# A two-layer model on eight cores: splitting the K and V loads of attention, merging the gate and up weight loads

## Chip, cores, metric

The kernel runs on all 8 cores of one Trainium2 chip, one batch element per core, with no exchange between them. The metric is the device time in microseconds of the slowest core.

## What is computed

Two layers over an input of 8 x 2048 x 1024, each of the form `x + a(norm(x)) + f(norm(x))`:

```
xn = layernorm(x)
x = x + selective_scan_block(xn) + complex_linear(xn)          # layer 0
xn = layernorm(x)
q, k, v = split(xn @ w_qkv)                # 16 heads of 64
attn = softmax(causal(rot(q) @ rot(k).T / 8)) @ v
gate, up = fp4(xn) @ fp4(w_gate).T, fp4(xn) @ fp4(w_up).T      # 1024 -> 2816
x = x + attn @ w_o + fp4(silu(gate) * up) @ fp4(w_down).T      # layer 1
```

`fp4` quantizes blocks of 16 numbers to a 4-bit grid times a scale and back.

## The kernel before

A core works through its 2048 tokens in four chunks of 512, c = 0 to 3; each chunk goes through both layers before the next begins. The weights of layer 1 are quantized once, ahead of the chunks, and kept in DRAM in bf16 (`wg_scr`, `wu_scr`, `wd_scr`). Rotated keys and values are kept there too (`rk_scr`, `v_scr`), so that later chunks can attend to earlier ones.

**Order and waits.** The program is written out in full by a small recorder, `KB`. Every operation goes into the list of its engine, with the names that it reads and writes, and `_emit` (L43) collects what it has to wait for: the last writer of every name it reads, and the last writer and all readers of every name it writes. Beside the names given by hand, `_auto` (L100) adds names of its own for every operand: `_keys` (L78) names each stretch of 4096 bytes of a row of the buffer that the operand touches (`GRAN`, L75). For operands in DRAM that reach over many stretches it is one name for all. `lay` turns the list into instructions. An engine carries out its list in order and stands at each wait; a DMA is issued by SP (`q="sync"`, the default) or by POOL (`q="gpsimd"`), also in the order of that engine's list, and a wait for a DMA is one for its landing.

**Attention** (L1140 to L1190). A chunk has `nkt` = 4(c+1) key tiles of 128, so 4, 8, 12 and 16. For each of 16 heads POOL issues three loads: `rqh` (the chunk's queries), `rkh` (64 x nkt*128, the head's keys) and `vh` (nkt groups of 65 columns on 128 partitions, 64 of them values in rows of 128 bytes, the last one a one for the sum of the weights). All three buffers are single. Then, for each key tile, TensorE multiplies a tile of `rkh` with `rqh` (the scores), ScalarE takes the exponential into one half of `pt_s` or `tbl`, and one tile later TensorE multiplies a tile of `vh` with it into one PSUM bank. Behind the last tile VectorE takes the reciprocal of the sum, ScalarE casts it, and a small product with `c_osq` spreads it over 64 rows. This product is in TensorE's list ahead of the next head's scores. `rkh` has 64 rows of 4096 bytes, `vh` rows of 2080 bytes.

**FFN, gate and up** (L1228 to L1297). The 2816 columns go in six passes, five of 512 and one of 256. Each pass loads its gate weights into `wg_b` over SP and its up weights into `wu_b` over POOL, in two DMAs each (input columns 0 to 3 of eight, then 4 to 7). Both buffers are single, with rows of 8192 bytes. A pass has four token tiles in two pairs; for each tile there are eight gate products and then eight up products. After a pair the quantization of the pair before it is emitted: ten passes or so on VectorE, products with the identity on TensorE, copies on ScalarE, and a store of each 128 x 128 block to `hqT_scr` over SP. So a pass's load of `wg_b` stands in SP's list behind the stores of an earlier pair. The weights of a chunk's first pass are in SP's list well ahead, behind the attention.

Of the kernel before, what the change touches and what calls it, by code (L numbers as in the profile page):

```python
# [986 lines left out]
def build_l1(kb, S, c, NCH, stage):  # L987
    ps = S["ps"]; psT16 = S["psT16"]; psT16b = S["psT16b"]; dram = S["dram"]
    cc = f"c{c}"
# [6 lines left out]
    rq_s, rkh, vh, rqh, avb = g["rq_s"], g["rkh"], g["vh"], g["rqh"], g["avb"]  # L996
# [4 lines left out]
    wg_b, wu_b = g["wg_b"], g["wu_b"]  # L1001
# [44 lines left out]
    for dc in range(8):  # L1046
        for wsec in range(3):
# [3 lines left out]
                   q="gpsimd")  # L1051
        for wsec, bank in [(0, 1), (1, 2), (2, 3)]:
            for ch in range(8):
# [4 lines left out]
                      start=(ch == 0), stop=(ch == 7))  # L1058
# [81 lines left out]
    nkt = 4 * (c + 1)  # L1140
    for h in range(NH):
        dc, rows = h // 2, (h % 2) * 64
        kb.dma(rqh[:, :], rq_s[rows:rows + 64, dc * 512:(dc + 1) * 512],
               [f"rq_{cc}_{dc}"], [f"rqh_{cc}_{h}"], q="gpsimd")
        kb.dma(rkh[:, 0:nkt * 128], dram["rk_scr"][dc][rows:rows + 64, 0:nkt * 128],
               [f"rks_c{ci}_{dc}" for ci in range(c + 1)], [f"rkh_{cc}_{h}"], q="gpsimd")
        kb.dma(vh[:, 0:nkt * 65].rearrange("p (kt e) -> p kt e", e=65)[:, :, 0:64],
               dram["v_scr"].rearrange("kt p e -> p kt e")[:, 0:nkt, h * 64:(h + 1) * 64],
               [f"vs_c{ci}_{h // 2}_{jj}" for ci in range(c + 1) for jj in range(4)],
               [f"vh_{cc}_{h}"], q="gpsimd")  # L1150
        sbanks = [4, 6, 1, 2]
        ptslots = [pt_s[:, 0:512], pt_s[:, 512:1024], tbl[:, 0:512], tbl[:, 512:1024]]
        pend_av = []
        for kt in range(nkt):
            sbk = sbanks[kt % 4]
            pts = ptslots[kt % 4]
            kb.mm(ps[sbk][:, :512], rkh[:, kt * 128:(kt + 1) * 128], rqh[:, :],
                  [f"rkh_{cc}_{h}", f"rqh_{cc}_{h}"], [f"ps_s_{cc}_{h}_{kt}", f"@ps{sbk}"])
            for fn_ in pend_av:
                fn_()  # L1160
            pend_av = []
            kb.act(pts, ps[sbk][:, :512], Act.Exp,
                   [f"ps_s_{cc}_{h}_{kt}", f"@ps{sbk}", f"shf_{cc}_{h}"],
                   [f"pt_{cc}_{h}_{kt}"], bias=shf_s[:, h:h + 1])
            if kt >= 4 * c:
                kb.tt(pts, pts, c_mask[:, (kt - 4 * c) * 512:(kt - 4 * c + 1) * 512],
                      Alu.mult, [f"pt_{cc}_{h}_{kt}", "cmask"], [f"pt_{cc}_{h}_{kt}"])
            avb_bk = 5 if h % 2 == 0 else 7
            rr_bk = 0 if h % 2 == 0 else 3
            def avfn(kt=kt, pts=pts, avb_bk=avb_bk):  # L1170
                kb.mm(ps[avb_bk][0:65, :512], vh[:, kt * 65:(kt + 1) * 65], pts,
                      [f"pt_{cc}_{h}_{kt}", f"vh_{cc}_{h}", "vh_ones"],
                      [f"ps_av_{cc}_{h}", f"@ps{avb_bk}"], start=(kt == 0), stop=(kt == nkt - 1))
            pend_av.append(avfn)
        for fn_ in pend_av:
            fn_()
        kb.recip(rcp_s[64:65, :512], ps[avb_bk][64:65, :512],
                 [f"ps_av_{cc}_{h}", f"@ps{avb_bk}"], [f"rcpf_{cc}_{h}"])
        kb.cp_s(hq_t[64:65, 0:512], rcp_s[64:65, :512], [f"rcpf_{cc}_{h}"], [f"rcpb_{cc}_{h}"])
        kb.mm(ps[rr_bk][0:64, :512], c_osq[64:65, 0:64], hq_t[64:65, 0:512],  # L1180
              [f"rcpb_{cc}_{h}", "onesq"], [f"ps_rr_{cc}_{h}", f"@ps{rr_bk}"])
        kb.cp_s(av_s[0:64, :512], ps[avb_bk][0:64, :512],
                [f"ps_av_{cc}_{h}", f"@ps{avb_bk}"], [f"avf_{cc}_{h}"])
        kb.tt(avb[:, :], av_s[0:64, :512], ps[rr_bk][0:64, :512], Alu.mult,
              [f"avf_{cc}_{h}", f"ps_rr_{cc}_{h}", f"@ps{rr_bk}"], [f"avn_{cc}_{h}"])
        kb.dma(dram["avn_scr"][h], avb[:, :], [f"avn_{cc}_{h}"], [f"avns_{cc}_{h}"])
        S["w2pump"](1)
# [11 lines left out]
    xqf_all = [f"xqf_{cc}_{dc}" for dc in range(8)]  # L1199
# [3 lines left out]
    for h in range(NH):  # L1203
        sl = h % 2
        kb.dma(avsl[sl], dram["avn_scr"][h], [f"avns_{cc}_{h}", f"avh{sl}"], [f"avh{sl}"],
               q="gpsimd")
        kb.dma(wosl[sl], dram["wo_scr"][h],
               [f"wo_scr_{h}", f"woh{sl}"], [f"woh{sl}"], q="gpsimd")
        for do in range(8):
# [3 lines left out]
                  start=(h == 0), stop=(h == NH - 1))  # L1213
# [13 lines left out]

    NS = [(i * 512, 512) for i in range(5)] + [(2560, 256)]  # L1228
    for nsi, (nso, nsw) in enumerate(NS):
        for hf in range(2):  # L1230
            kb.dma(wg_b[:, hf * 2048:(hf + 1) * 2048].rearrange("p (kc m) -> p kc m", kc=4)[:, :, 0:nsw],
                   dram["wg_scr"].rearrange("kc p m -> p kc m")[:, hf * 4:hf * 4 + 4, nso:nso + nsw],
                   [f"wqs_w_gate_{kc}_{nt}" for nt in range(22) for kc in range(4 * hf, 4 * hf + 4)]
                   + [f"wg_bh{hf}"], [f"wg_bh{hf}"])
            kb.dma(wu_b[:, hf * 2048:(hf + 1) * 2048].rearrange("p (kc m) -> p kc m", kc=4)[:, :, 0:nsw],
                   dram["wu_scr"].rearrange("kc p m -> p kc m")[:, hf * 4:hf * 4 + 4, nso:nso + nsw],
                   [f"wqs_w_up_{kc}_{nt}" for nt in range(22) for kc in range(4 * hf, 4 * hf + 4)]
                   + [f"wu_bh{hf}"], [f"wu_bh{hf}"], q="gpsimd")
        W_H = g["W_H"]
        hqb = [hq_t, bc_f[:, 128:384].bitcast(BF16)]  # L1240
        hbufs = [W_H, bufD]
        for jp in range(2):
            hb = hbufs[(2 * nsi + jp) % 2]
            for j in (2 * jp, 2 * jp + 1):
                gb, ub = (1, 2) if j % 2 == 0 else (6, 7)
                for kc in range(8):
                    kb.mm(ps[gb][:, :nsw], rq_s[:, kc * 512 + j * 128: kc * 512 + (j + 1) * 128],
                          wg_b[:, kc * 512: kc * 512 + nsw],
                          xqf_all + [f"wg_bh{kc // 4}"], [f"ps_g_{cc}_{nsi}_{j}", f"@ps{gb}", f"wg_bh{kc // 4}"],
                          start=(kc == 0), stop=(kc == 7))  # L1250
                for kc in range(8):
                    kb.mm(ps[ub][:, :nsw], rq_s[:, kc * 512 + j * 128: kc * 512 + (j + 1) * 128],
                          wu_b[:, kc * 512: kc * 512 + nsw],
                          xqf_all + [f"wu_bh{kc // 4}"], [f"ps_u_{cc}_{nsi}_{j}", f"@ps{ub}", f"wu_bh{kc // 4}"],
                          start=(kc == 0), stop=(kc == 7))
                gsb = [g_s, bc_f[:, 384:896]][j % 2]
                kb.act(gsb[:, :nsw], ps[gb][:, :nsw], Act.Silu, [f"ps_g_{cc}_{nsi}_{j}", f"@ps{gb}"],
                       [f"sig_{cc}_{nsi}_{j}"])
                kb.tt(hb[:, (j % 2) * nsw:(j % 2) * nsw + nsw], gsb[:, :nsw], ps[ub][:, :nsw],
                      Alu.mult,  # L1260
                      [f"sig_{cc}_{nsi}_{j}", f"ps_u_{cc}_{nsi}_{j}", f"@ps{ub}"], [f"hh_{cc}_{nsi}_{j}"])
            def qfn(nsi=nsi, nso=nso, nsw=nsw, jp=jp, hb=hb):
                quant_wide(hb[:, 0:2 * nsw],
                           [f"hh_{cc}_{nsi}_{2 * jp}", f"hh_{cc}_{nsi}_{2 * jp + 1}"],
                           f"hq_{cc}_{nsi}_{jp}", 2 * nsw // 16,
                           [(hq_t[:, :nsw], f"hq_{cc}_{nsi}_{2 * jp}"),
                            (bc_f[:, 128:384].bitcast(BF16)[:, :nsw], f"hq_{cc}_{nsi}_{2 * jp + 1}")])
                for j in (2 * jp, 2 * jp + 1):
                    for i in range(nsw // 128):
                        fc = (nso // 128) + i  # L1270
                        pv = psT16 if i % 2 == 0 else psT16b
                        pk = "@ps0" if i % 2 == 0 else "@ps3"
                        wslot = wtt[:, (i % 4) * 128:(i % 4 + 1) * 128]
                        kb.transp(pv[:, :], hqb[j % 2][:, i * 128:(i + 1) * 128], c_identb[:],
                                  [f"hq_{cc}_{nsi}_{j}", "ident_bf16"], [f"psT{i % 2}", pk])
                        kb.act(wslot, pv[:, :], Act.Copy, [f"psT{i % 2}", pk], [f"wtt{i % 4}"])
                        kb.dma(dram["hqT_scr"][j][fc], wslot, [f"wtt{i % 4}"], [f"hqT_{cc}_{j}_{fc}"])
            for fn_ in S.get("pend_q", []):
                fn_()
            S["pend_q"] = [qfn]  # L1280
# [5 lines left out]
    for fc in range(22):  # L1286
# [6 lines left out]
        for j in range(4):  # L1293
            for half in range(2):
# [5 lines left out]
                      start=(fc == 0), stop=(fc == 21))  # L1300
# [31 lines left out]
```

How the kernel before makes its waits and increments, by code:

```python
            def body(o):  # L194
# [5 lines left out]
                        if pe == eng and not pk and not isdma:  # L200
                            if pseq >= floor and eng != "tensor":
                                o.drain()
                                floor = seq
                            continue
                        if pk:
                            slot = pidx % self.NDMA
                            need = 16 * (pidx // self.NDMA + 1)
                            key = (pe, "q", slot)
                            if hw.get(key, -1) < need:
                                o.wait_ge(qsems[pe][slot], need)
                                hw[key] = need
                        else:
                            need = pidx + 1
                            key = (pe, "c")
                            if hw.get(key, -1) < need:
                                o.wait_ge(sems[pe], need)
                                hw[key] = need
                    if isdma:
                        _, didx = kinds[seq]
                        slot = didx % self.NDMA
                        rnd = didx // self.NDMA
                        if rnd > 0:
                            key = (eng, "q", slot)
                            need = 16 * rnd
                            if hw.get(key, -1) < need:
                                o.wait_ge(qsems[eng][slot], need)
                                hw[key] = need
                        fn(o).then_inc(qsems[eng][slot], 16)
                    else:
```

## Time and profile before

| | us |
|---|---|
| median of 2 runs (9583.1 to 9588.54) | 9585.82 |
| the profiled execution, its own time | 9584.54 |
| its span on the slowest core, core 3 | 9583.5 |
| spans of the eight cores | 9552.6 to 9583.5 |

| engine | busy us | share of the span |
|---|---|---|
| VectorE | 4220.9 | 44% |
| TensorE | 3372.8 | 35% |
| ScalarE | 1711.2 | 18% |
| GpSimd | 1667.9 | 17% |
| DMA: queue of SP, queue of POOL | | 5.9%, 5.0% of 16 engines |

No engine is busy for half of the span: the stages follow each other, and in each of them engines wait in turn. The mean granted TensorE clock of the eight cores is 0.65. The profile shows the slowest core; its times count from its first instruction. L117 and L135 are the recorder's matmul and transpose, L113 its DMA issue, L139 its activation, L151 its two-operand VectorE or GpSimd instruction.

### The profile page before, as it was taken

How to read it: one execution, taken by the hardware profiler on the slowest of the kernel's cores; microseconds unless marked ns; L12 is line 12 of the kernel's file. 1: busy time of each engine (PE TensorE's matmuls, PEld its weight loads, DVE VectorE, ACT ScalarE, POOL GpSimd, SP SyncE). 2: the span in 40 equal slices, each digit the busy share in tenths (PEclk: the TensorE clock that was granted, in tenths of full speed). 3: DMA queues.
4: the chain of work that ended last, by engine and by line, in shares of the span. 5: the costliest groups of instructions: out<-in, count | busy, mean ns of one | idle time of the engine just before them, and what ended most of it. 6: DMA issues, size and time to landing. Idle time of an engine off the chain costs nothing.

```text
span 9583.5 us, 54152 instructions; the slowest of 8 cores (9552.6 to 9583.5 us)
## 1 busy us (share of the span) xinstructions
PE 3372.8 (35%) x8618; PEld 1004.3 (10%) x8618; DVE 4220.9 (44%) x5380; ACT 1711.2 (18%) x3504; POOL 1667.9 (17%) x1432
## 2 busy tenths in 40 slices
PE   0000000025443323545532245456322454564323
PEld 0000000001110101111110111111111111111111
DVE  6655465337444341753334427532344175313331
ACT  1111111112121110212300112133011121342010
POOL 1111111015211000531110015210100152101100
PEclk9999999985555555556555555555555555555556
DMA  2221011110010111001001110010011100100111
GB/s 55 59 78 47 26 31 29 33 22 1 25 31 20 30 28 56 1 12 38 25 18 32 37 37 1 22 35 22 22 32 35 40 1 21 37 22 21 31 29 47
DMA packets 331314, 284.67 MB, mean 30 GB/s; under 512 B 232913, under 2 KB 276217, under 8 KB 330978
## 3 DMA queue, kind: packets, MB, share of 16 engines
q1 hardware_dynamic: 289314, 149.04, 5.9%
q0 software_dynamic: 41664, 132.16, 5.0%
q14 instruction: 249, 2.04, 0.1%
q8 instruction: 87, 1.43, 0.1%
HBM read 214.48 MB, written 62.39 MB: 29 GB/s over the span
## 4 chain that ended last, share of the span: by engine, by line
PE 24%; DMA 24%; DVE 17%; DVEq 14%; issue 9%; ACT 8%; POOLq 2%; POOL 1%; SPq 1%; ACTq 1%
PE ps L117 21%; DVEq L202 13%; DMA hqT_scr<-wtt 4%; DVE W_CC L162 3%; DMA w_f<-hqT_scr 3%; DMA wd_scr<-wtt 2%; DMA w_kv<-wqkv_scr 2%; DVE W_H L178 2%; PE ps L135 2%; ACT wtt L139 2%; ACT pt_s L139 2%; DVE W_VA L170 2%; POOLq L202 2%; DVE W_VA L151 2%; ACT tbl L139 1%
## 5 line engine op out<-in xcount | busy, mean ns | idle before, releaser
L151 POOL TENSOR_TENSOR q_sp<-q_sp,q_am 128x512 f32<-128x512 f32 (+2 forms) x112 | 126.8, 1132 | 3608.3 <-DVE q_am L158 1989.8
L151 POOL TENSOR_TENSOR hc_s<-W_VA,bc_f 128x512 bf16<-128x512 f32 x256 | 527.6, 2061 | 1103.0 <-DVE W_VA L170 864.5
L135 PE MATMUL ps<-c_identb,wnk 128*128 128x128 bf16 x528 | 128.8, 270 | 1654.3 <-DVE wnk L151 861.3
L139 ACT ACTIVATE wtt<-ps 128x128 bf16<-128x128 bf16 x848 | 234.9, 277 | 2473.0 <-PE ps L135 1077.5
L117 PE MATMUL ps<-wnk,w_f 128*128 128x512 bf16 x704 | 308.7, 617 | 381.5 <-DMA w_f<-hqT_scr 336.2
L162 DVE SCALAR_TENSOR_TENSOR W_CC<-W_VA,W_CC 128x1024 bf16<-128x1024 f32 (+2 forms) x336 | 394.2, 1173 | 26.9 <-issue 1.8
L162 DVE SCALAR_TENSOR_TENSOR W_EE<-W_VA,W_EE 128x1024 bf16<-128x1024 f32 (+2 forms) x336 | 390.8, 1163 | 0.0
L117 PE MATMUL ps<-rqh,rkh 64*128 64x512 bf16 x640 | 374.8, 606 | 0.3
L151 DVE TENSOR_TENSOR bufA<-bufA,ps 128x128 f32<-128x128 f32 x256 | 69.5, 286 | 623.4 <-PE ps L135 617.1
L135 PE MATMUL ps<-c_identb,hq_t 128*128 128x128 bf16 x176 | 40.1, 265 | 861.3 <-DVE hq_t L151 773.4
L151 DVE TENSOR_TENSOR pt_s<-pt_s,c_mask 128x512 bf16<-128x512 bf16 x128 | 54.4, 425 | 632.4 <-ACT pt_s L139 632.4
L151 POOL TENSOR_TENSOR qs_c<-av_s,bc_f 128x512 bf16<-128x512 f32 x256 | 321.9, 1257 | 0.0
L151 DVE TENSOR_TENSOR bufD<-bufA,ps 128x512 f32<-128x512 f32 x32 | 22.0, 687 | 642.8 <-PE ps L117 604.6
L170 DVE TENSOR_TENSOR_SCAN W_VA<-W_EE,carry,W_CC 128x512 f32<-128x512 bf16 x192 | 293.1, 1527 | 18.4 <-POOL hc_s L151 1.0
L117 PE MATMUL ps<-wg_b,rq_s 128*128 128x512 bf16 (+1 forms) x768 | 236.8, 468 | 168.1 <-DMA wg_b<-wg_scr 165.9
L139 ACT ACTIVATE W_EE<-ps,w_acol 128x512 bf16<-128x512 f32 x256 | 175.9, 687 | 640.9 <-PE ps L117 558.3
L117 PE MATMUL ps<-hc_s,c_S 128*128 128x512 bf16 x256 | 147.5, 576 | 383.4 <-POOL hc_s L151 383.4
L139 ACT ACTIVATE pt_s<-ps,shf_s 128x512 bf16<-128x512 f32 x320 | 219.1, 685 | 287.5 <-PE ps L117 287.5
L139 ACT ACTIVATE tbl<-ps,shf_s 128x512 bf16<-128x512 f32 x320 | 219.0, 684 | 251.7 <-PE ps L117 244.6
L135 PE MATMUL ps<-c_identf,bufB 128*128 128x128 f32 x256 | 112.1, 446 | 419.6 <-DVE bufB L158 308.5
L117 PE MATMUL ps<-xn_fb,w_kv 128*128 128x512 bf16 x768 | 237.1, 482 | 44.4 <-DMA w_kv<-wqkv_scr 44.4
L151 DVE TENSOR_TENSOR W_H<-g_s,ps 128x512 f32<-128x512 f32 (+1 forms) x24 | 15.4, 643 | 526.4 <-PE ps L117 526.4
(240 smaller groups left out, 7813.5 us busy)
## 6 DMA issues: line engine op xcount, KB each, us to landing
w_kv<-wqkv_scr POOLq DMA_DIRECT2D x96, 256.0 KB, 4.1
wnk<-wd_scr SPq DMA_DIRECT2D x88, 256.0 KB, 2.6
wg_b<-wg_scr SPq DMA_DIRECT2D x40, 512.0 KB, 4.5
wu_b<-wu_scr POOLq DMA_DIRECT2D x40, 512.0 KB, 4.8
hqT_scr<-wtt SPq DMA_DIRECT2D x352, 32.0 KB, 1.5
w_f<-hqT_scr POOLq DMA_DIRECT2D x88, 128.0 KB, 3.1
w_stage<-w_down POOLq DMA_DIRECT2D x16, 512.0 KB, 4.1
bufB<-x SPq DMA_DIRECT2D x16, 512.0 KB, 5.6
```

Source lines behind the costliest of these rows:

```text
L117: self._emit("tensor", lambda o: o.matmul(psb, lhsT, rhs, start=start, stop=stop), r, w)
L135: self._emit("tensor", lambda o: o.transpose(psb, in_, ident), r, w)
L139: self._emit("scalar", lambda o: o.activation(out, in_, func, bias=bias, scale=scale), r, w)
L151: self._emit(eng, lambda o: o.tensor_tensor(out, a, b, op), r, w)
L162: self._emit(eng, lambda o: o.scalar_tensor_tensor(out, in0, scalar, in1, op0, op1), r, w)
L170: self._emit("vector", lambda o: o.tensor_tensor_scan(out, d0, d1, init, Alu.mult, Alu.add), r, w)
L178: self._emit("vector", lambda o: o.reciprocal(out, in_), r, w)
L202: o.drain()
```

## The change

In attention, the `rkh` and `vh` loads of a head with 8 key tiles or more become two each, first the lower half of the key tiles (`nh1`), then the upper, in the order K0, V0, K1, V1, all on POOL. Each half has a name of its own, which the products with its tiles read, and which they now also write. With 4 key tiles (chunk 0) there is one load as before. In the FFN, the two loads of `wg_b` become one, on SP, and the two of `wu_b` one, on POOL, with one name each.

```diff
-        kb.dma(rkh[:, 0:nkt * 128], dram["rk_scr"][dc][rows:rows + 64, 0:nkt * 128],
-               [f"rks_c{ci}_{dc}" for ci in range(c + 1)], [f"rkh_{cc}_{h}"], q="gpsimd")
-        kb.dma(vh[:, 0:nkt * 65].rearrange("p (kt e) -> p kt e", e=65)[:, :, 0:64],
-               dram["v_scr"].rearrange("kt p e -> p kt e")[:, 0:nkt, h * 64:(h + 1) * 64],
...
+        nh1 = nkt // 2 if nkt >= 8 else nkt
+        kb.dma(rkh[:, 0:nh1 * 128], dram["rk_scr"][dc][rows:rows + 64, 0:nh1 * 128],
+               [f"rks_c{ci}_{dc}" for ci in range((nh1 + 3) // 4)], [f"rkh_{cc}_{h}_0"], q="gpsimd")
+        kb.dma(vh[:, 0:nh1 * 65].rearrange("p (kt e) -> p kt e", e=65)[:, :, 0:64],
+               dram["v_scr"].rearrange("kt p e -> p kt e")[:, 0:nh1, h * 64:(h + 1) * 64],
...
+               [f"vh_{cc}_{h}_0"], q="gpsimd")
+        if nh1 < nkt:
+            kb.dma(rkh[:, nh1 * 128:nkt * 128], dram["rk_scr"][dc][rows:rows + 64, nh1 * 128:nkt * 128],
+                   [f"rks_c{ci}_{dc}" for ci in range(c + 1)], [f"rkh_{cc}_{h}_1"], q="gpsimd")
+            kb.dma(vh[:, nh1 * 65:nkt * 65].rearrange("p (kt e) -> p kt e", e=65)[:, :, 0:64],
...
+                   [f"vh_{cc}_{h}_1"], q="gpsimd")
...
+            khf = 0 if kt < nh1 else 1
             kb.mm(ps[sbk][:, :512], rkh[:, kt * 128:(kt + 1) * 128], rqh[:, :],
-                  [f"rkh_{cc}_{h}", f"rqh_{cc}_{h}"], [f"ps_s_{cc}_{h}_{kt}", f"@ps{sbk}"])
+                  [f"rkh_{cc}_{h}_{khf}", f"rqh_{cc}_{h}"], [f"ps_s_{cc}_{h}_{kt}", f"@ps{sbk}",
+                   f"rkh_{cc}_{h}_{khf}"])
...
                 kb.mm(ps[avb_bk][0:65, :512], vh[:, kt * 65:(kt + 1) * 65], pts,
-                      [f"pt_{cc}_{h}_{kt}", f"vh_{cc}_{h}", "vh_ones"],
-                      [f"ps_av_{cc}_{h}", f"@ps{avb_bk}"], start=(kt == 0), stop=(kt == nkt - 1))
+                      [f"pt_{cc}_{h}_{kt}", f"vh_{cc}_{h}_{vhf}", "vh_ones"],
+                      [f"ps_av_{cc}_{h}", f"@ps{avb_bk}", f"vh_{cc}_{h}_{vhf}"],
+                      start=(kt == 0), stop=(kt == nkt - 1))
...
-        for hf in range(2):
-            kb.dma(wg_b[:, hf * 2048:(hf + 1) * 2048].rearrange("p (kc m) -> p kc m", kc=4)[:, :, 0:nsw],
-                   dram["wg_scr"].rearrange("kc p m -> p kc m")[:, hf * 4:hf * 4 + 4, nso:nso + nsw],
...
+        kb.dma(wg_b[:].rearrange("p (kc m) -> p kc m", kc=8)[:, :, 0:nsw],
+               dram["wg_scr"].rearrange("kc p m -> p kc m")[:, :, nso:nso + nsw],
+               [f"wqs_w_gate_{kc}_{nt}" for nt in range(22) for kc in range(8)] + ["wg_b"],
+               ["wg_b"])
+        kb.dma(wu_b[:].rearrange("p (kc m) -> p kc m", kc=8)[:, :, 0:nsw],
...
+               ["wu_b"], q="gpsimd")
```

## Rows read from the trace of the kernel before

**Rows 1.** The page's chain that ended last, by engine.

```profile
PE 24%; DMA 24%; DVE 17%; DVEq 14%; issue 9%; ACT 8%; POOLq 2%; POOL 1%; SPq 1%; ACTq 1%
```

**Rows 2.** Timeline, one head change of chunk 3: start, duration, engine, operation, idle before.

```profile
8657.76 0.53 POOL L113 DMA_DIRECT2D rkh<-rk_scr  x1
...
8659.47 3.36 DVE L178 RECIPROCAL W_H<-ps 1x512 f32<-1x512 f32 x1 [0.90 <-PE ps L117]
8660.06 1.18 POOL L113 DMA_DIRECT2D vh<-v_scr  x1 [1.77 <-PE ps L117]
...
8663.67 0.60 PE L117 MATMUL ps<-hq_t,c_osq 1*64 1x512 bf16 x1 [4.35 <-ACT hq_t L143]
...
8664.20 1.03 PE L117 MATMUL ps<-rqh,rkh 64*128 64x512 bf16 x2
...
8665.73 0.61 PE L117 MATMUL ps<-pt_s,vh 128*65 128x512 bf16 x1 [0.50 <-ACT pt_s L139]
```

**Rows 3.** DMA issues by size: count, KB each, median us to landing.

```profile
vh<-v_scr POOLq DMA_DIRECT2D x16, 256.0 KB, 5.3
...
vh<-v_scr POOLq DMA_DIRECT2D x16, 192.0 KB, 4.3
...
wg_b<-wg_scr SPq DMA_DIRECT2D x8, 256.0 KB, 3.2
rkh<-rk_scr POOLq DMA_DIRECT2D x16, 128.0 KB, 2.6
vh<-v_scr POOLq DMA_DIRECT2D x16, 128.0 KB, 3.5
rkh<-rk_scr POOLq DMA_DIRECT2D x16, 64.0 KB, 2.2
vh<-v_scr POOLq DMA_DIRECT2D x16, 64.0 KB, 2.6
```

**Rows 4.** Timeline, the same step in chunks 1 and 2.

```profile
4551.61 0.91 POOL L113 DMA_DIRECT2D vh<-v_scr  x1 [1.72 <-PE ps L117]
4557.35 0.61 PE L117 MATMUL ps<-pt_s,vh 128*65 128x512 bf16 x1 [0.50 <-ACT pt_s L139]
...
6570.46 1.05 POOL L113 DMA_DIRECT2D vh<-v_scr  x1 [1.76 <-PE ps L117]
6576.14 0.61 PE L117 MATMUL ps<-pt_s,vh 128*65 128x512 bf16 x1 [0.50 <-ACT pt_s L139]
```

**Rows 5.** The chain in order of time, two `w_kv` loads: start, us, link.

```profile
4401.78 3.91 DMA w_kv<-wqkv_scr
4405.74 0.47 issue
4406.22 3.90 DMA w_kv<-wqkv_scr
4410.12 0.14 issue
```

**Rows 6.** Groups by line, TensorE's products with `vh` (one half of them).

```profile
L117 PE MATMUL ps<-pt_s,vh 128*65 128x512 bf16 x320 | 195.6, 611 | 141.5 <-DVE pt_s L151 79.0 <-ACT pt_s L139 61.8 <-DMA vh<-v_scr 0.7
```

**Rows 7.** The chain in order of time, one gate load of chunk 3.

```profile
8993.75 3.98 DMA wg_b<-wg_scr
...
8997.86 9.75 PE ps L117 x32
```

**Rows 8.** Instructions on `wg_b` in 8990 to 9004 us: issues, and time to landing.

```profile
L113 SPq DMA_DIRECT2D wg_b<-wg_scr x2: 371/384/398, 8993.8 to 8994.3; - x2
...
DMA to landing us min/median/max: 4.0/4.4/4.9
```

**Rows 9.** Waits over the whole span: us in total, times, longest.

```profile
PE ps L117 <- DMA wg_b<-wg_scr: 165.9, 20, 9.2
```

**Rows 10.** Timeline, issue and first use of one pass's up weights.

```profile
8966.20 1.53 POOL L113 DMA_DIRECT2D wu_b<-wu_scr  x2
...
9001.23 2.92 PE L117 MATMUL ps<-wu_b,rq_s 128*128 128x512 bf16 x8
```

More of the change, by code:

```diff
@@ L1144, in build_l1 @@
                [f"rq_{cc}_{dc}"], [f"rqh_{cc}_{h}"], q="gpsimd")
-        kb.dma(rkh[:, 0:nkt * 128], dram["rk_scr"][dc][rows:rows + 64, 0:nkt * 128],
-               [f"rks_c{ci}_{dc}" for ci in range(c + 1)], [f"rkh_{cc}_{h}"], q="gpsimd")
-        kb.dma(vh[:, 0:nkt * 65].rearrange("p (kt e) -> p kt e", e=65)[:, :, 0:64],
-               dram["v_scr"].rearrange("kt p e -> p kt e")[:, 0:nkt, h * 64:(h + 1) * 64],
-               [f"vs_c{ci}_{h // 2}_{jj}" for ci in range(c + 1) for jj in range(4)],
-               [f"vh_{cc}_{h}"], q="gpsimd")
+        nh1 = nkt // 2 if nkt >= 8 else nkt
[3 more added lines that the diff above has]
+               dram["v_scr"].rearrange("kt p e -> p kt e")[:, 0:nh1, h * 64:(h + 1) * 64],
+               [f"vs_c{ci}_{h // 2}_{jj}" for ci in range((nh1 + 3) // 4) for jj in range(4)],
+               [f"vh_{cc}_{h}_0"], q="gpsimd")
[3 more added lines that the diff above has]
+            kb.dma(vh[:, nh1 * 65:nkt * 65].rearrange("p (kt e) -> p kt e", e=65)[:, :, 0:64],
+                   dram["v_scr"].rearrange("kt p e -> p kt e")[:, nh1:nkt, h * 64:(h + 1) * 64],
+                   [f"vs_c{ci}_{h // 2}_{jj}" for ci in range(c + 1) for jj in range(4)],
+                   [f"vh_{cc}_{h}_1"], q="gpsimd")
         sbanks = [4, 6, 1, 2]
@@ L1169, in build_l1, with avfn @@
             rr_bk = 0 if h % 2 == 0 else 3
-            def avfn(kt=kt, pts=pts, avb_bk=avb_bk):
+            def avfn(kt=kt, pts=pts, avb_bk=avb_bk, vhf=(0 if kt < nh1 else 1)):
                 kb.mm(ps[avb_bk][0:65, :512], vh[:, kt * 65:(kt + 1) * 65], pts,
-                      [f"pt_{cc}_{h}_{kt}", f"vh_{cc}_{h}", "vh_ones"],
-                      [f"ps_av_{cc}_{h}", f"@ps{avb_bk}"], start=(kt == 0), stop=(kt == nkt - 1))
+                      [f"pt_{cc}_{h}_{kt}", f"vh_{cc}_{h}_{vhf}", "vh_ones"],
+                      [f"ps_av_{cc}_{h}", f"@ps{avb_bk}", f"vh_{cc}_{h}_{vhf}"],
+                      start=(kt == 0), stop=(kt == nkt - 1))
             pend_av.append(avfn)
@@ L1229, in build_l1 @@
     for nsi, (nso, nsw) in enumerate(NS):
-        for hf in range(2):
-            kb.dma(wg_b[:, hf * 2048:(hf + 1) * 2048].rearrange("p (kc m) -> p kc m", kc=4)[:, :, 0:nsw],
-                   dram["wg_scr"].rearrange("kc p m -> p kc m")[:, hf * 4:hf * 4 + 4, nso:nso + nsw],
[L1233 to L1238, printed above, removed]
+        kb.dma(wg_b[:].rearrange("p (kc m) -> p kc m", kc=8)[:, :, 0:nsw],
[3 more added lines that the diff above has]
+        kb.dma(wu_b[:].rearrange("p (kc m) -> p kc m", kc=8)[:, :, 0:nsw],
+               dram["wu_scr"].rearrange("kc p m -> p kc m")[:, :, nso:nso + nsw],
+               [f"wqs_w_up_{kc}_{nt}" for nt in range(22) for kc in range(8)] + ["wu_b"],
+               ["wu_b"], q="gpsimd")
         W_H = g["W_H"]
@@ L1248, in build_l1 @@
                           wg_b[:, kc * 512: kc * 512 + nsw],
-                          xqf_all + [f"wg_bh{kc // 4}"], [f"ps_g_{cc}_{nsi}_{j}", f"@ps{gb}", f"wg_bh{kc // 4}"],
+                          xqf_all + ["wg_b"], [f"ps_g_{cc}_{nsi}_{j}", f"@ps{gb}"],
                           start=(kc == 0), stop=(kc == 7))
@@ L1253, in build_l1 @@
                           wu_b[:, kc * 512: kc * 512 + nsw],
-                          xqf_all + [f"wu_bh{kc // 4}"], [f"ps_u_{cc}_{nsi}_{j}", f"@ps{ub}", f"wu_bh{kc // 4}"],
+                          xqf_all + ["wu_b"], [f"ps_u_{cc}_{nsi}_{j}", f"@ps{ub}"],
                           start=(kc == 0), stop=(kc == 7))
```

## Prediction

> **What bounds the kernel now.** I read the page's chain first: its end is reached through four kinds of links in turn, and DMA latency carries as much of it as TensorE does, 24% each [rows 1]. So a transfer counts here wherever an engine stands and waits for it, however idle the DMA engines are. The change touches two kinds of transfers, and for each I looked for the place where it ends last.
>
> The first are the K and V loads of an attention head. The reader is to see in the timeline of one head change of the last chunk [rows 2] that the K load is issued at 8657.76 and the V load at 8660.06, after the previous head's last product with `vh`; that meanwhile VectorE computes a reciprocal of 3.36 us, on which the small product at 8663.67 waits; and that the next head's scores stand behind that product on TensorE and start at 8664.20. The first product with `vh` starts at 8665.73, and what ended its wait was ScalarE's exponential, not the load. The V load takes 5.3 us to land with 16 key tiles [rows 3], so it is there at 8665.36, some 0.4 us ahead. Over the whole run one wait of 0.7 us for `vh` is seen [rows 6]. The loads are thus hidden, K with room, V with almost none.
>
> The second are the gate weights. The chain through the FFN of the last chunk goes straight through one: issued at 8993.75, it lands 3.98 us later and TensorE starts at 8997.86 [rows 7]. In the list of waits it stands 20 times, 165.9 us in all [rows 9]; the idle time begins before the issue, since the load stands on SP's queue behind the stores of the quantized activations. 20 is five of the six column passes in four chunks: the first pass's weights are loaded long before.
>
> **The change part by part.** *Attention split.* The names given to the two halves suggest that a head may start on its first half. The tracker adds names of its own: one per 4096 bytes of a row. `rkh` has 4096 bytes in a row and `vh` 2080, so each is one such name. Two things follow from how `_emit` collects and `lay` issues the waits. The second half writes what the first wrote, so POOL waits for the first to land before it issues the second. And a product with any tile of `vh` reads that name, whose last writer is the second half: the first product waits for both. The head starts no earlier, and its load becomes two in a row.
>
> This pattern is in the trace already: the three pieces of `w_kv` share names in the same way, and the chain shows the first piece 3.91 us, 0.53 us until POOL issues the next (3.91 after 4401.78 is 4405.69, the issue is at 4406.22), 3.90 us for that one, and 0.14 us until TensorE goes on [rows 5].
>
> Now the sum for one head, from the issue of the first V half. A V load of 8 key tiles lands in 3.5 us, one of 4 tiles in 2.6 us [rows 3]; for 6 tiles I take the middle, 3.05 us. Chunk 3 (two halves of 8): 3.5 + 0.53 + 3.5 + 0.14 = 7.67 us until the product can start, against 8665.73 - 8660.06 = 5.67 us [rows 2], so 2.00 us late. Chunk 2 (two of 6): 3.05 + 0.53 + 3.05 + 0.14 = 6.77 against 5.68 us [rows 4], 1.09 late. Chunk 1 (two of 4): 2.6 + 0.53 + 2.6 + 0.14 = 5.87 against 5.74 us [rows 4], 0.13 late. Chunk 0 has four tiles and is not split. The K halves: the second is issued after the first V half's issue, about 1 us on, and needs 2.6 us at most by the rows of the same size [rows 3]; it lands around the time the scores start, and a few tenths late would vanish in the wait for `vh`.
>
> What stands behind these waits: on POOL, behind the second V half, only the next head's `rqh` load, which waits for TensorE far longer anyway. On TensorE, behind the first product with `vh`, everything: the exponential of the second key tile writes the half of `pt_s` beside the one that this product reads, under one name, so it waits too. Nothing makes the time up, and the head shifts by the whole delay. 15 heads of a chunk have this boundary; the first head's loads are issued while the score preparation still runs, and I cost them nothing (three heads at 2.00 us if that cover failed, 6 us). Attention: 15 x (2.00 + 1.09 + 0.13) = 48.3 us.
>
> Bounds: at the lower end the halves take no longer than K loads of the same size, 2.6 and 2.2 us [rows 3]: 5.87 us in chunk 3, 0.20 late, and in the others no delay, 3 us in all. At the upper end a half takes as long as its whole, 5.3, 4.3 and 3.5 us: 11.27, 9.27 and 7.67 us, so 5.60, 3.59 and 1.93 us late, 166.8 us in all. I take the V rows, because they are the same transfer with the same row length at exactly the size of the half. No gain is possible here: the only wait for these loads was 0.7 us.
>
> *Merged gate weights.* Before, the gate products of columns 0 to 3 wait for the first half alone, whose name is its own, since each half of `wg_b` fills exactly 4096 bytes. The second, issued 0.5 us after the first, lands 4.9 us after its issue [rows 8], so 5.4 us after the first's, while TensorE is still on the first four products. After, the first product waits for all of it. With the same bytes through the same queue I let the merged transfer land when the second half does: 5.4 - 4.0 = 1.4 us later, in 16 passes 22.4 us. In the narrow last pass a half is 256 KB and takes 3.2 us [rows 3]; the merged one has 512 KB, for which I take the 4.0 us of such a transfer [rows 8]: 0.8 us, four times, 3.2 us. Together 25.6 us. The lower end is nothing (it lands like one half), the upper two halves after each other, 4.0 us more 16 times and 3.2 us 4 times, 76.8 us.
>
> Here the Trainium skill's page "DMA: Bandwidth & Descriptors" (Anatomy of one DMA) has a fit, made for transfers issued by POOL: 2.0 us plus bytes / 436e3; an estimate from it is 3.2 us for 512 KB and 4.4 us for 1 MB, so 1.2 us for the merge in place of 1.4, and the 16 passes would cost 19 us. The row of 4.0 us for 512 KB is longer than the page has it, and the sum stays with the rows.
>
> *Merged up weights.* Issued by POOL at 8966.20, used at 9001.23 [rows 10]: the FP4 passes on VectorE and the stores lie between, 35 us against some 6. Nothing; without that cover it would be the 1.4 us of the gate. One issue less on SP and POOL in each pass frees engines that then wait anyway: nothing.
>
> Sum: 48.3 + 25.6 = 73.9 us on the profiled run's own 9584.5 us: 9658 us. (The median of the runs shown is 1.3 us higher.)
>
> **The rivals.** *The V halves are quick enough* (13 in 100). If a half costs what a K load of its size does, attention loses 3 us and the merge 25.6: 9613 us. The Trainium skill's fit named above speaks for it: by it a 128 KB half is an estimate of 2.3 us. Against it stands the row, 3.5 us for that very transfer.
>
> *The merge pays* (3 in 100), the case that ends faster. Place: the 20 gate waits; price: the merged transfer would have to land before the 4.0 us at which the first half does now, and that is where it decides. If it came down to the 3.2 us of a 256 KB load, 0.8 us would be won 16 times, 12.8 us, and with attention hidden the time is about 9572 us. The Trainium skill speaks for merging (same page, Rules for kernel authors: coalesce, 1 MiB per DMA for bandwidth). Against it: the size rows rise with the bytes throughout [rows 3].
>
> *The split halves hardly get shorter* (9 in 100): with the upper end for the halves attention loses 166.8 us, and 192.4 with the merge, so 9777 us, 2% over. It decides only with all of that, halves of 5.3, 4.3 and 3.5 us. Against it: the V rows fall with the bytes, to 3.5 and 2.6 us at the halves' own sizes. For it: in those rows no second K half stood in the same queue.
>
> **How the numbers follow.** The forecast has the other 75 in 100. Its own range is 9632 to 9690. At the lower end POOL's 0.53 us fall away (1.47, 0.56 and 0 us late, 30.5 us) and the merge costs two thirds, 17 us; at the upper one each of the 45 heads is 0.5 us later still, 22.5 us, and the merge costs 0.5 us more, 10 us. For 8 in 10 I go down to 9610, just past the first rival, and up to 9715, not quite half way to the last. About 2% is what a measurement of this kernel can tell from no change; the forecast is 0.8%. Over 2% slower needs the last rival in full: 4 in 100. Over 2% faster has no mechanism here: 1 in 100. Within 2%: 95.
>
> **What would show it.** Waits of POOL's `vh` issue for the `vh` transfer, and of TensorE for `vh`, near 48 us in 30 to 45 waits; the step from the first V issue to the first product 7.7 us in chunk 3, 6.8 in chunk 2, unchanged in chunk 1; the wait for `wg_b` from 165.9 to about 190 us, still 20 times. A head of the last chunk that is as long as before would refute the first term, a gate load landing by 4.4 us the second; scores that wait for the second K half well past the wait for `vh` would mean that I overlooked the queue.

## Result and profile after

| | before | after |
|---|---|---|
| median, us | 9592.1 (6 runs, 9583.1 to 9604.4) | 9702.6 (7 runs, 9693.8 to 9709.5) |
| ratio | | 1.0114 [1.0101, 1.0126] |
| profiled execution, its span | 9584.5, 9583.5 | 9702.6, 9701.5 (core 7) |

The change costs 110 us (1.1%). The page's chain of the kernel after, by engine, answers to [rows 1]: DMA latency rose from 24% to 27%. By line, the V load now has 3% of the span in it; before it was not among the lines named.

```profile
DMA 27%; PE 23%; DVE 15%; DVEq 14%; issue 10%; ACT 7%; POOLq 2%; POOL 1%; SPq 1%; ACTq 1%
```

The list of waits over the span (us in total, times, longest) shows where it goes. POOL and TensorE wait for `vh`, 48 and 44 times, about once per head of chunks 1 to 3; for `wg_b` TensorE waits as often as in [rows 9], and 26.0 us more.

```profile
PE ps L117 <- DMA wg_b<-wg_scr: 191.9, 20, 10.7
...
POOL vh L113 <- DMA vh<-v_scr: 128.1, 48, 3.6
...
PE ps L117 <- DMA vh<-v_scr: 99.2, 44, 3.9
...
PE ps L117 <- DMA rkh<-rk_scr: 4.7, 14, 0.5
```

The groups by line (busy us, mean ns, idle before and what ended it) give the net amounts. The products with `vh` in [rows 6] were idle for 141.5 us, and are now for 218.5, 77.0 more: the new 99.2 us of waits for `vh` swallow 21.6 us of waits for the exponential, which were 61.8.

```profile
L117 PE MATMUL ps<-rqh,rkh 64*128 64x512 bf16 x640 | 374.5, 605 | 5.4 <-DMA rkh<-rk_scr 4.7 <-issue 0.5
...
L117 PE MATMUL ps<-pt_s,vh 128*65 128x512 bf16 x320 | 195.7, 611 | 218.5 <-DMA vh<-v_scr 99.2 <-DVE pt_s L151 79.1 <-ACT pt_s L139 40.2
L117 PE MATMUL ps<-wu_b,rq_s 128*128 128x512 bf16 (+1 forms) x768 | 190.4, 397 | 0.0
```

So the trace has 77.0 + 26.0 us of new idle time, and 5 us in front of the scores. One head change of chunk 3, in the chain in order of time (start, us, link), shows the two V halves one after the other, as forecast, but each link a little longer. A `DMA` link runs from the issue of a transfer to its landing; L210 is the line of the recorder that writes a wait for a DMA:

```profile
8734.48 4.08 DMA vh<-v_scr
8738.56 0.02 issue
8738.58 0.02 POOLq L210
8738.60 0.64 issue
8739.25 0.02 POOLq L210
8739.26 0.00 issue
8739.26 3.57 DMA vh<-v_scr
8742.83 0.24 issue
8743.07 0.62 PE ps L117
```

From the first issue at 8734.48 to the product at 8743.07 are 8.59 us, where [rows 2] had 5.67 and the forecast 7.67.

### The profile page after: what moved, and what is told of

It reads as the page before. It is cut to its first block, busy times and chain, and to the rows that moved or that the text cites. A ratio compares the mean times of both kernels' runs of the same rounds, so it can differ in the third digit from the quotient of the medians.

```text
span 9701.5 us, 54273 instructions; the slowest of 8 cores (9661.6 to 9701.5 us)
## 1 busy us (share of the span) xinstructions
PE 3360.6 (35%) x8618; PEld 1004.3 (10%) x8618; DVE 4218.6 (43%) x5380; ACT 1713.5 (18%) x3504; POOL 1707.8 (18%) x1504
## 4 chain that ended last, share of the span: by engine, by line
DMA 27%; PE 23%; DVE 15%; DVEq 14%; issue 10%; ACT 7%; POOLq 2%; POOL 1%; SPq 1%; ACTq 1%
PE ps L117 20%; DVEq L202 13%; DMA hqT_scr<-wtt 4%; DVE W_CC L162 3%; DMA vh<-v_scr 3%; DMA w_f<-hqT_scr 3%; DMA wd_scr<-wtt 2%; DMA w_kv<-wqkv_scr 2%; PE ps L135 2%; ACT wtt L139 2%; DVE W_VA L170 2%; DVE W_VA L151 1%; POOLq L202 1%; ACT tbl L139 1%; DMA wg_scr<-wtt 1%
## 5 line engine op out<-in xcount | busy, mean ns | idle before, releaser
L117 PE MATMUL ps<-wg_b,rq_s 128*128 128x512 bf16 (+1 forms) x768 | 240.7, 475 | 194.1 <-DMA wg_b<-wg_scr 191.9
L117 PE MATMUL ps<-pt_s,vh 128*65 128x512 bf16 x320 | 195.7, 611 | 218.5 <-DMA vh<-v_scr 99.2
```

What stands on the lines that cost most here:

```text
L117: self._emit("tensor", lambda o: o.matmul(psb, lhsT, rhs, start=start, stop=stop), r, w)
```

## Experiments

All of these kernels compute the whole reference. Ratios stand against runs of the kernel before on the same chip, with a 95% interval. The questions were: do the two parts add up; is it the shared name of the tracker or the splitting that costs; why is the step longer than forecast; and what is there to gain at these waits.

### The two parts alone

`e1_split_only` has the attention part of the diff, `e2_merge_only` the FFN part, both word for word.

```diff
+        nh1 = nkt // 2 if nkt >= 8 else nkt
...
+        if nh1 < nkt:
...
```

> The attention split alone, gate and up loads in two halves as before. Theory: the parts add, and the steps from the first V issue to the first product with vh that the changed kernel shows (about 6.3, 7.6 and 8.9 us in chunks 1 to 3, against 5.7) make 15 x (0.6 + 1.9 + 3.2) = 85 us: 85 us over before, ratio 1.009, TensorE waiting some 100 us for vh in about 45 waits. Rival, by the size of the prediction's first term: 48 us (1.005), and the rest of the 110 us comes from the two changes together or from the FFN.

```diff
-        for hf in range(2):
...
+        kb.dma(wg_b[:].rearrange("p (kc m) -> p kc m", kc=8)[:, :, 0:nsw],
...
```

> The merged gate and up loads alone, attention as before. Theory: the 1 MB load lands 5.5 us after its issue, the first half did at 4.0, so 16 x 1.4 + 4 x 0.8 = 26 us over before, ratio 1.0027, 20 waits for wg_b of about 192 us in all. Rival: 60 us (1.006), if the part of the loss that the prediction missed lies here. A merge that pays would be below 1.000.

Measured: the split 9667.2 us, 1.0082 [1.0069, 1.0096], 80 us more than the 9586.8 of before; the merge 9601.8 us, 1.0014 [1.0005, 1.0023], 15 us more. Together 95, against 110 for the whole change on another occasion; the intervals overlap (the whole: 97 to 121; the parts: 66 to 92 and 5 to 22), and whether some of it arises only with both is open.

The merge was measured smaller than its wait. TensorE's wait for the gate weights grew as forecast, by 26.0 us, to the very figure of the kernel after, but the up products behind them became quicker. These are the group rows of before, then those of `e2_merge_only`:

```profile
L117 PE MATMUL ps<-wg_b,rq_s 128*128 128x512 bf16 (+1 forms) x768 | 236.8, 468 | 168.1 <-DMA wg_b<-wg_scr 165.9 <-DVE bufA L151 2.2
...
L117 PE MATMUL ps<-wu_b,rq_s 128*128 128x512 bf16 (+1 forms) x768 | 201.0, 413 | 0.0
```

```profile
L117 PE MATMUL ps<-wg_b,rq_s 128*128 128x512 bf16 (+1 forms) x768 | 240.3, 475 | 194.1 <-DMA wg_b<-wg_scr 191.9 <-DVE bufA L151 2.2
...
L117 PE MATMUL ps<-wu_b,rq_s 128*128 128x512 bf16 (+1 forms) x768 | 190.5, 397 | 0.0
```

The up products' 190.5 us stand against 201.0 in the trace of before, and against 194.1 to 198.5 in the six kernels of this section that leave the FFN as it was (those with numbers 1, 3, 4, 6, 9 and 10): they are 4 to 10 us quicker. The gate products are slower instead, 240.3 us against 236.8, and 236.4 to 239.4 in those six. Both rows together are 430.8 us, against 437.8, and 431.0 to 436.2 in the six, so the products give back 0 to 7 us of the 26.0. That leaves 19 to 26 us by the traces where the times have 15, with an interval that ends at 22; what makes up the rest is open.

How up products become quicker is seen in the pass of [rows 7]. Its first gate products before, and their stretches (us; busy time of PE, PEld, DVE, ACT and POOL with the number of instructions; granted clock, DMA share, GB/s):

```profile
8997.86 3.57 PE L117 MATMUL ps<-wg_b,rq_s 128*128 128x512 bf16 x8 [8.22 <-DMA wg_b<-wg_scr]
```

```profile
8997.80:9001.20 3.40, 3.33 (x8) 1.12 (x9) 0.00 (x0) 0.00 (x0) 0.00 (x0) 0.50 0.18 58
9001.20:9004.00 2.80, 2.80 (x10) 1.04 (x9) 0.00 (x0) 0.60 (x1) 0.00 (x0) 0.63 0.00 0
9004.00:9009.00 5.00, 3.60 (x17) 1.46 (x15) 1.93 (x3) 1.63 (x3) 0.00 (x0) 1.00 0.00 0
```

The same pass in `e2_merge_only`:

```profile
9013.42 3.57 PE L117 MATMUL ps<-wg_b,rq_s 128*128 128x512 bf16 x8 [9.56 <-DMA wg_b<-wg_scr]
9016.78 2.68 PE L117 MATMUL ps<-wu_b,rq_s 128*128 128x512 bf16 x8
```

```profile
9013.40:9016.80 3.40, 3.38 (x9) 1.19 (x10) 0.00 (x0) 0.00 (x0) 0.00 (x0) 0.50 0.02 5
9016.80:9019.30 2.50, 2.50 (x9) 0.98 (x8) 0.00 (x0) 0.60 (x1) 0.00 (x0) 0.69 0.00 0
```

In both the first eight gate products take 3.57 us at a granted clock of 0.50, the 1.2 GHz level, after TensorE has stood idle for 8.22 and 9.56 us. The rise to 2.4 GHz falls into the eight up products (0.63 and 0.69 on average), and in this pass it comes earlier in the merged kernel: they take 2.68 us against the 2.92 us of [rows 10]. Why it comes earlier was not tested.

### Which half of the split costs

`e3_v_split` splits the V load alone, with K whole; `e9_k_split` splits K alone, in the order K0, V, K1.

The edit of `e3_v_split`:

```diff
...
-               dram["v_scr"].rearrange("kt p e -> p kt e")[:, 0:nkt, h * 64:(h + 1) * 64],
...
+               dram["v_scr"].rearrange("kt p e -> p kt e")[:, 0:nh1, h * 64:(h + 1) * 64],
...
+        if nh1 < nkt:
...
+                   dram["v_scr"].rearrange("kt p e -> p kt e")[:, nh1:nkt, h * 64:(h + 1) * 64],
...
```

> Only V is split, K is one load as before, FFN as before: the order on POOL is K, V0, V1, and no K half comes between the V halves. Theory (the second K half, which stands in the queue behind the first V half, makes that one land late): V1 is issued 4.0 us after V0 in chunk 3 (3.5 us landing and 0.5 us until POOL goes on), the first product starts at 7.7, 6.8 and 5.9 us, 48 us over before, ratio 1.005. Rival (a V half in a pair is slower whatever is between): 4.9 us and 8.9 us in chunk 3 as in the changed kernel, 80 us over before, 1.0085.

That of `e9_k_split`; the new load stands behind the one of V:

```diff
-        kb.dma(rkh[:, 0:nkt * 128], dram["rk_scr"][dc][rows:rows + 64, 0:nkt * 128],
...
+        kb.dma(rkh[:, 0:nh1 * 128], dram["rk_scr"][dc][rows:rows + 64, 0:nh1 * 128],
...
+        if nh1 < nkt:
+            kb.dma(rkh[:, nh1 * 128:nkt * 128], dram["rk_scr"][dc][rows:rows + 64, nh1 * 128:nkt * 128],
...
```

> Only the K load of a head is split: K0, V whole, K1; the FFN is as before. Theory (a transfer in the queue behind another delays it, and this, not the V split, is what made V0 land 0.65 us later in chunk 3): the whole V load of chunk 3 lands in about 5.9 us instead of 5.3, the step from its issue to the first product is 6.1 to 6.4 us instead of 5.7, and the time about 10 us above before. Rival (the delay needs two split loads): V lands in 5.3 us, the step stays at 5.7, no change in time.

Measured for V alone: 9659.3 us, 1.0073 [1.0060, 1.0086], 72 us of the 80. The medians of the chain's links, over the 12 to 15 heads of a chunk that it passes through, show what K1 does in the queue (us; forecast values come from rows 3 and 5, and the sum is that of the medians):

| chunk | kernel | V0 lands | until V1's issue | V1 lands | until TensorE | sum |
|---|---|---|---|---|---|---|
| 3 | forecast | 3.5 | 0.53 | 3.5 | 0.14 | 7.67 |
| 3 | after | 4.05 | 0.77 | 3.67 | 0.25 | 8.74 |
| 3 | `e1_split_only` | 4.11 | 0.76 | 3.76 | 0.27 | 8.90 |
| 3 | `e3_v_split` | 3.45 | 0.72 | 3.60 | 0.24 | 8.01 |
| 2 | forecast | 3.05 | 0.53 | 3.05 | 0.14 | 6.77 |
| 2 | after | 3.49 | 0.78 | 3.05 | 0.27 | 7.59 |
| 2 | `e3_v_split` | 3.00 | 0.71 | 3.09 | 0.24 | 7.04 |
| 1 | forecast | 2.6 | 0.53 | 2.6 | 0.14 | 5.87 |
| 1 | after | 2.70 | 0.72 | 2.67 | 0.25 | 6.34 |
| 1 | `e3_v_split` | 2.58 | 0.78 | 2.62 | 0.24 | 6.22 |

With K whole, V0 takes the time that the forecast took from [rows 3], to 0.05 us. With K1 issued about a microsecond behind it on the same queue, it takes 0.6 us more in chunk 3, 0.5 in chunk 2 and 0.1 in chunk 1.

Against the steps of before ([rows 2] and [rows 4]) the sums of `e3_v_split` are 2.34, 1.36 and 0.48 us late, 63 us over 15 heads of each chunk; those of the kernel after make 84. The times, 72 and 80 us with intervals of 58 to 82 and 66 to 92, are too close to size K1's share by themselves.

K alone took 9634.6 us in one run, against 9582.1 in one run of before, some 50 us more where I had expected 10; I had looked at V's landing and not at K1's. V did land later, 5.9 us where [rows 3] has 5.3, but that is not what the head waits for. The chain of `e9_k_split`:

```profile
8674.99 0.29 issue
8675.27 5.13 DMA rkh<-rk_scr
8680.41 0.14 issue
8680.54 0.59 PE ps L117
```

K1 has 128 KB, and a K load of that size, which stands ahead of V, lands in 2.6 us by [rows 3]; behind the 256 KB of V it needs 5.13, and the first scores, which share its name, wait for it: 47.4 us over the span in 30 waits, which are the heads of chunks 2 and 3. So each of the two transfers in the queue pays for the other, the later one the most, and a half that is harmless by its size is on the path by its place. In the kernel after K1 stands behind a V half only, and TensorE's waits for it are 4.7 us. In the head shown above the scores start 3.60 us after its issue:

```profile
8735.39 0.53 POOL L113 DMA_DIRECT2D rkh<-rk_scr  x1
...
8738.99 1.01 PE L117 MATMUL ps<-rqh,rkh 64*128 64x512 bf16 x2 [0.26 <-DMA rkh<-rk_scr]
```

### What the POOL gap is

From V0's landing to V1's issue the forecast had 0.53 us. In chunk 3 of `e3_v_split` this gap goes by turns from 0.65 to 0.9 us. A long one, from its chain:

```profile
8601.07 3.49 DMA vh<-v_scr
8604.57 0.02 issue
8604.59 0.02 POOLq L210
8604.61 0.04 issue
8604.65 0.02 POOLq L210
...
8604.85 0.60 issue
8605.45 0.02 POOLq L210
8605.46 0.00 issue
8605.47 3.60 DMA vh<-v_scr
```

Behind the wait for V0 stand further waits, for the stores of V, that had long been met; each costs 0.06 us (0.02 and 0.04) after the landing. `e10_v0_all_waits` is `e3_v_split` with these waits given to V0 as well, where POOL waits anyway:

```diff
-               [f"vs_c{ci}_{h // 2}_{jj}" for ci in range((nh1 + 3) // 4) for jj in range(4)],
+               [f"vs_c{ci}_{h // 2}_{jj}" for ci in range(c + 1) for jj in range(4)],
```

> As the kernel with V alone split, but V0 carries the waits for all stores of V, so that V1's own list of waits has little left besides V0's landing. Theory (the part of POOL's wake-up above 0.53 us is a list of waits that are already met): the gap from V0's landing to V1's issue falls in the even heads of chunk 3 from about 0.9 us to the 0.65 us of the odd ones, 0.1 to 0.25 us in half of the heads, under 10 us in all against the 9659 us of that kernel. Rival (the gap is the wake-up itself): it stays at 0.9 in even heads, and the time does not move.

Measured: in chunk 3 the gap is 0.64 to 0.72 us in all heads (0.65 to 1.18 without the edit), and TensorE's wait for `vh` falls by 10.1 us:

```profile
POOL vh L113 <- DMA vh<-v_scr: 136.4, 48, 4.1
...
PE ps L117 <- DMA vh<-v_scr: 76.7, 41, 3.0
```

`e3_v_split` has 86.8 us there. The one time of 9641.0 us, against 9647.8 to 9668.1 of that kernel on another occasion, can't size 10 us. The part above 0.65 us is thus a list of met waits. The 0.65 itself is POOL's step from a landing to an issue in chunk 3; it is no fixed figure, since in chunk 1 of the same trace some heads have 0.55, as `w_kv` has in [rows 5]. What makes up that tenth was not tested.

### Names of its own for each half

`e4_split_names` has the whole attention split, but the tracker names `rkh` by 512 bytes and `vh` by 260, so that the halves share no name. The output projection, which uses `rkh` as a buffer too, is held to its old waits by a common name, `rkhX`.

```diff
+    GRANS = {"rkh": 512, "vh": 260}
...
-            g = KB.GRAN
+            g = KB.GRANS.get(name, KB.GRAN)
...
-               [f"wo_scr_{h}", f"woh{sl}"], [f"woh{sl}"], q="gpsimd")
+               [f"wo_scr_{h}", f"woh{sl}"], [f"woh{sl}"] + (["rkhX"] if sl else []), q="gpsimd")
```

> The attention split of the change, FFN as before, but the tracker names rkh in stretches of 512 bytes and vh in stretches of 260 bytes, so that the halves have no name in common; the output projection, which uses rkh again, keeps its waits by one added name. Same loads, same order. Theory (the shared name is the cause): POOL issues V1 behind K1 without a wait, the first product waits for V0 alone and starts 5.7 us after its issue as before, and the time is that of before within 0.2%. Rival (the smaller loads in one queue are the cause, whatever the names): the first product stays late by 1 us or more in chunk 3 and the time is 30 us or more over before.

Measured: 9586.7 us, 1.0001 [0.9992, 1.0010]. The waits of POOL and TensorE for `vh` are gone from the list, and the products with `vh` stand idle as in [rows 6]:

```profile
L118 PE MATMUL ps<-pt_s,vh 128*65 128x512 bf16 x320 | 195.7, 612 | 141.8 <-DVE pt_s L152 79.3 <-ACT pt_s L140 62.6
```

The transfers themselves are slower than in the kernel after, 4.2 us for 128 KB of V and 3.3 for 128 KB of K by the sizes of its issues where that one has 3.9 and 2.7, but they run beside each other and beside work. So the loss of the split is the shared name, all of it; and a split that works gains nothing, since the loads were hidden. The forecast's reading of [rows 6], no gain possible, holds. The finer names remove two things at once, POOL's wait for V0 ahead of V1 and the first product's wait for both halves; what each costs by itself was not separated.

### What can be gained at these waits

Four quarters in place of two halves for the gate weights (`e8_gate_quarters`, with `wg_b` named by 2048 bytes) are the reverse of the merge. `e5_gate_early` keeps the halves and moves the issue: the next pass's gate loads are put on SP's list after the last products of a pass, ahead of the stores that the pair's quantization emits. `e6_wo_names` changes no operation and only names `rkh` by 1024 bytes, so that in the output projection the pieces of `rkh` that hold activations and weights of alternate heads no longer share a name. `e7_early_and_names` has both of these.

```diff
-        for hf in range(2):
+        for hf in range(4):
...
```

> The kernel before with the gate weights loaded in four quarters of two input columns each, named in stretches of 2048 bytes, the up weights in two halves as before. It is the change's merge turned the other way. Theory (TensorE waits for the first piece only, and a piece of 256 KB lands in 3.2 us where one of 512 KB takes 4.0): the 20 waits shrink by 0.8 us each, some 13 to 16 us in all, ratio 0.998 to 0.999, less what is given back because TensorE starts earlier and stays at its lower clock longer. Rival (more issues cost more than the earlier start brings): 0 to 10 us slower.

```diff
+            if jp == 1 and nsi + 1 < len(NS):
+                wgload(nsi + 1)
             for fn_ in S.get("pend_q", []):
                 fn_()
```

> The kernel before with the two halves of the gate weights of the next pass issued on SP as soon as this pass's products are recorded, ahead of the stores of the quantized activations, in place of behind them. Theory (the place in SP's list and the landing, not the size of the load, make the 20 waits of 8.3 us): the load lands under the quantization, the wait for wg_b falls from 166 us to under 10, and 140 to 165 us are won, ratio 0.983 to 0.985. Rival (the next pass waits for another link just behind, the bank or the silu): less than 60 us are won, ratio above 0.994.

```diff
+    GRANS = {"rkh": 1024}
...
-            g = KB.GRAN
+            g = KB.GRANS.get(name, KB.GRAN)
```

> The kernel before with rkh named in stretches of 1024 bytes in place of 4096, nothing else. The output projection keeps two heads' attention rows and one of its two weight buffers in rkh; by one name for all of them its loads wait for each other and for the products of the head before. Theory (one name for several uses serialises loads here as it does for the split halves): the waits for rkh<-wo_scr and w_oh<-wo_scr, 292 us in all, fall by more than half, and 150 to 260 us are won, ratio 0.973 to 0.984. Rival (the transfers themselves are the limit, the names cost nothing): under 30 us, ratio above 0.997.

> Both of the two changes just named, the gate weights issued early and rkh named in stretches of 1024 bytes. Theory: they lie in different stages, so their gains add, 290 to 420 us, ratio 0.956 to 0.970. Rival: the load of the first pass or POOL's up load comes in the way of the output projection and the sum falls short by over a quarter.

| | us | ratio to before |
|---|---|---|
| `e8_gate_quarters` | 9567.4 | 0.9982 [0.9973, 0.9991] |
| `e5_gate_early` | 9400.7 | 0.9809 [0.9794, 0.9824] |
| `e6_wo_names` | 9297.1 | 0.9698 [0.9684, 0.9711] |
| `e7_early_and_names` | 9117.4 | 0.9512 [0.9499, 0.9525] |

(before 9585.2 in the same runs.) The quarters take 14.6 us from the wait for `wg_b`, now in more and shorter pieces, and win 18 us. Nothing of it is seen to be given back: the up products take 193.3 us, no more than in any kernel with the FFN as it was.

```profile
PE ps L118 <- DMA wg_b<-wg_scr: 151.3, 36, 8.3
```

The early issue takes away the whole wait and wins 184 us; the up products are quicker too, 185.2 us in all against 201.0 (194.1 at least with the FFN as it was). The group row of `e5_gate_early` has 2.2 us idle where before had 168.1:

```profile
L117 PE MATMUL ps<-wg_b,rq_s 128*128 128x512 bf16 (+1 forms) x768 | 235.7, 467 | 2.2 <-DVE bufA L151 2.2
```

The names of the output projection are worth most. First the waits of before, then those of `e6_wo_names`; 284.7 us of them go, and 288 us are won. In attention the products with `vh` idle for 141.5 us as in [rows 6], so the gain lies in the output projection.

```profile
PE ps L117 <- DMA rkh<-wo_scr: 187.7, 32, 6.6
...
PE ps L117 <- DMA w_oh<-wo_scr: 104.6, 28, 4.0
```

```profile
PE ps L118 <- DMA rkh<-wo_scr: 4.3, 12, 0.9
...
PE ps L118 <- DMA w_oh<-wo_scr: 3.3, 12, 0.5
```

The two add up: 184 + 288 = 472 us, and `e7_early_and_names` wins 468. It is faster than both kernels of this study.

The Trainium skill's page "DMA: Bandwidth & Descriptors" (Rules for kernel authors) advises to issue a DMA early, compute, and wait late; `e5_gate_early` agrees with it, 184 us. The same table of the Trainium skill advises to coalesce many small transfers, and 1 MiB or more per DMA for bandwidth. Here a consumer waits that can start on the first part: the 1 MB load lost 15 us to two halves, and these 18 us to four quarters.

## Why the prediction was right, and where it was too small

**The mechanism** was the forecast one, and its place too: two V loads in a row through one name, TensorE behind the second (`e4_split_names` removes the name and with it the loss). 9702.6 us lies in the given range, but above the likeliest case's own upper end of 9690, 45 us over the forecast. That it lies inside is in part luck: the attention term was 32 us too small and the merge 11 us too large, and the end of 9715 was set between two cases and not added up from terms. Of the 45 us these two make 21; 8 more are the median of before, 9592.1 here where the forecast started from 9584.5, and the other 15 are what the whole costs over its two parts, which stays open. The remark that about 2% can be told from no change was too cautious: the interval of the ratio is 0.25% wide.

**The attention term** was the one mis-sized: 48.3 us forecast, 80 measured alone. By the table of links the steps of the kernel after are 8.74, 7.59 and 6.34 us, against 5.67, 5.68 and 5.74 before, so 3.07, 1.91 and 0.60 late, and 15 x 5.58 = 83.7 us. The 35 us between that and 48.3 lie in these steps, each 15 times over three chunks:
- V0's landing, 3.5, 3.05 and 2.6 us "by the V rows": 0.55 + 0.44 + 0.10 late, 16 us. The remark under the last rival, that no second K half stood in the queue in those rows, was the reason, and I gave it no price. `e3_v_split` shows it: without K1 V0 lands as the rows say.
- POOL's 0.53 us from `w_kv` [rows 5]: 0.24 + 0.25 + 0.19, 10 us. The row was of a load without further waits in its list. With the met waits moved away the gap is 0.65 us in chunk 3 (`e10_v0_all_waits`), so they are half of the 0.24 there; the rest is open.
- TensorE's 0.14 us from the same row: 0.24 to 0.27 in all chunks, 5 us. Why this step takes longer here than for `w_kv`, or than for K1 in `e9_k_split` (0.14), was not tested.
- V1's landing: 0.17, 0 and 0.07, 4 us.

**The bound** that I gave these steps in the likeliest case's own range, half a microsecond for each of 45 heads, was too small: they came to 0.8 on average. Chunk 1, "unchanged" among the signs to look for, is 0.60 us late, since each link is longer even there.

**The sign of near 48 us** of waits was wrong by the same sizes, and by its construction: 99.2 us at TensorE hold 21.6 that had been waits for the exponential, and POOL's 128.1 us are what is left of V0's landings once K1 is issued, part of them while VectorE's reciprocal and the scores are still under way. Of the counts, TensorE's 44 lies in the 30 to 45 given, POOL's 48 above it.

**K1** was forecast to land around the time the scores start, in 2.6 us at most. In chunk 3 it took about 3.5; the scores waited for it 14 times, 0.5 us at most, and that vanished in the wait for `vh` as said. `e9_k_split` shows that the reasoning behind it, a landing by size alone, was unsafe: in another order the same half lands in 5.13 us and costs some 50.

**The merge term**: the wait was right to a half microsecond, 25.6 forecast, 26.0 in the trace, 20 times. The time is not: 15 us [5, 22] were measured. The products behind a later gate load, which the sum left alone, give back 0 to 7 us by the group rows; the rest of the difference is open. 1 MB lands in 5.5 us, where [rows 8] had made 5.4. The Trainium skill's fit (page "DMA: Bandwidth & Descriptors", Anatomy of one DMA), made for transfers issued by POOL, would be an estimate of 4.4 us for 1 MB and of 2.3 us for a V half of 128 KB. POOL's merged up load of 1 MB lands in 6.0 us in the kernel after and the V half, undisturbed, in 3.45, so the fit is too low for both, and the rival that it spoke for fell.

**The rivals.** V halves as quick as K loads: refuted by 3.45 us. The merge pays: refuted by `e2_merge_only`, whose interval lies above 1. Halves as slow as their whole: refuted, though 4.05 us went a third of the way from 3.5 to 5.3.

## What to carry to other kernels

Before a load is split, look at who names its buffer: if both parts write or are read under one name, the split makes two transfers in a row out of one, and it costs a full landing per use minus what the smaller size saves. Price a landing by a row with the same neighbours in its queue, and a wait's end by a row with the same list of waits behind it; a load is worth issuing earlier, and rarely worth resizing, where an engine stands idle for it. Names for stretches of 4096 bytes, which made the split cost 80 us, cost 288 us in a place that the change didn't touch: a list of waits by buffer shows such places at once.

## What the runs showed of the hardware

- A transfer issued a microsecond behind another on POOL's queue delays the first: V0 of 128 KB 4.05 to 4.11 us with K1 behind it, 3.45 without; V of 256 KB 5.9 us with K1, 5.3 without. The later one pays more: K1 of 128 KB 5.13 us behind 256 KB of V, 2.6 where K goes first.
- A wait that is already met is not free when it stands behind one that isn't: 0.06 us each in POOL's list.
- From a landing to the next issue POOL took 0.64 us at least in chunk 3 (with nothing else to wait for) and 0.55 in heads of chunk 1; TensorE took 0.24 us from V1's landing to its product, and 0.14 from K1's in `e9_k_split`.
- In the gate pass shown TensorE starts at a granted clock of 0.50 (1.2 GHz) after idling 8.22 us for its weights, and 9.56 with the load merged; the upper level comes within the following eight up products, which took 2.92 and 2.68 us.
